# Expert weights split once into high and low parts and kept in DRAM; all gate/up tiles, then all of down

## The edit

The five pieces of 128 x 256 of each expert (three gate/up, two down) are split during the two dense stages and written to DRAM, high and low side by side (256 KB a piece). One tile of a dense stage splits two pieces, the next one. The expert stages load the split pieces straight into the tiles that the matmuls read, one buffer for each piece; the weight splits there are gone. The order of TensorE becomes all three gate/up tiles of the next turn, then all of down of this one.

```diff
+PIECE, PIECES = 256, 5
+SPLIT_STEPS = 2 * NCH * (T0 // 2)
+SPLIT_SIZES = (2, 1)
...
+                            sp.wait_ge(ex_low_done[b], n)
+                            sp.dma_start(ex_raw[b][:], expert_raw[b][n - 1]).then_inc(ex_in[b], 16)
...
+                def expert_high(n, b):
+                    act.wait_ge(ex_in[b], 16 * n)
+                    act.wait_ge(ex_stored[b], 16 * n)
+                    nc.scalar.activation(ex_split[b][:, :, 0], ex_raw[b][:], ACT.Copy).then_inc(ex_high_done[b], 1)
+
+                def expert_store(n, b):
+                    act.wait_ge(ex_low_done[b], n + 1)
+                    act.dma_start(expert_split[b][n - 1], ex_split[b][:].bitcast(F32)).then_inc(ex_stored[b], 16)
...
                     with act.Fori(0, pairs - 1) as h:
                         for b in range(2):
+                            expert_high(first + h, b)
                             values(first + h, b)
                             gu_high_part(first + h + 1, b)
+                            expert_store(first + h, b)
                     for b in range(2):
+                        expert_high(last, b)
                         values(last, b)
+                        expert_store(last, b)
+                for b in range(2):
+                    act.wait_ge(ex_stored[b], 16 * (NCH * (run + 1) * pairs + 1))
...
-                        product(first + h, 0)
-                        product(first + h, 1)
+                        for b in range(2):
+                            dve.wait_ge(ex_high_done[b], first + h + 1)
+                            nc.vector.tensor_tensor(ex_split[b][:, :, 1], ex_raw[b][:], ex_split[b][:, :, 0].bitcast(F32),
+                                                    ALU.subtract).then_inc(ex_low_done[b], 1)
+                            product(first + h, b)
...
-        gu_raw, gu_high, gu_low = ([sb(f"{name}{j}", [P, KT, P], dt) for j in range(3)] for name, dt in
-                                   (("gu_raw", F32), ("gu_high", F32R), ("gu_low", F32R)))
-        dn_raw = sb("dn_raw", [P, 2, 2, HID])
-        dn_high, dn_low = sb("dn_high", [P, 2, HID], F32R), sb("dn_low", [P, 2, HID], F32R)
+        gu = [sb(f"gu{j}", [P, 2, KT, P], F32R) for j in range(3)]
+        dn = [sb(f"dn{i}", [P, 2, HID], F32R) for i in range(2)]
...
-                        slot, landed = sp.snap(parity, min_val=0, max_val=1), None if alone else sp.snap(16 * before)
-                        for j in range(3):
-                            if not alone:
-                                sp.wait_ge(gu_split[j], n)
-                            sp.dma_start(gu_raw[j][:], w_gu[e, j]).then_inc(gu_in[j], 16)
+                        slot = sp.snap(parity, min_val=0, max_val=1)
+
+                        def piece(i, to, landed, freed):
+                            sp.wait_ge(freed, n)
+                            sp.dma_start(to.bitcast(F32), w_split[e, i]).then_inc(landed, 16)
+
+                        for j in range(2):
+                            piece(j, gu[j][:].rearrange("p i k z -> p i (k z)"), gu_in[j], gu_done[j])
                         if not alone:
-                            sp.wait_ge(w_in, landed)
+                            sp.wait_ge(w_in, 16 * before)
                             sp.wait_ge(weighted[1], n)
                         sp.dma_start(w_all[:, bass.ds(slot, 1)], w_rows[bass.ds(e, 1), c].to_broadcast([P, CH]).unsqueeze(1)
                                      ).then_inc(w_in, 16)
-                        if not alone:
-                            sp.wait_ge(dn_in, landed)
-                            sp.wait_ge(dn_split, n)
-                        sp.dma_start(dn_raw[:, bass.ds(slot, 1)], w_dn[bass.ds(e, 1)].rearrange("e p k h -> p e k h")
-                                     ).then_inc(dn_in, 16)
+                        piece(2, gu[2][:].rearrange("p i k z -> p i (k z)"), gu_in[2], gu_done[2])
+                        piece(3, dn[0][:], dn_in[0], down_done[0])
+                        piece(4, dn[1][:], dn_in[1], down_done[1])
...
+                        pool.wait_ge(weighted[1], n + 1)
...
-                    pool.wait_ge(dn_high_done, n + 1)
-                    pool.wait_ge(weighted[1], n + 2)
-                    nc.gpsimd.tensor_tensor(dn_low[:].unsqueeze(1), dn_raw[:, bass.ds(n & 1, 1)],
-                                            dn_high[:].bitcast(F32).unsqueeze(1), ALU.subtract).then_inc(dn_split, 1)
...
-                        pe.wait_ge(gu_split[j], n + 1)
+                        pe.wait_ge(gu_in[j], 16 * n)
                         pe.wait_ge(freed, n)
                         for kt in range(KT):
-                            w, w_low = gu_high[j][:, kt, 0:m], gu_low[j][:, kt, 0:m]
+                            w, w_low = gu[j][:, 0, kt, 0:m], gu[j][:, 1, kt, 0:m]
...
                 def down_head(n, start=False):
-                    pe.wait_ge(dn_split, n + 2)
+                    pe.wait_ge(dn_in[0], 16 * n)
                     pe.wait_ge(h_split[0], n + 1)
...
-                    gate_up(first + 1, c, (0, 1))
+                    gate_up(first + 1, c)
                     pe.wait_ge(y_added, c + C0)
                     down_head(first, start=True)
-                    gate_up(first + 1, c, (2,))
                     down_tail(first)
                     with pe.Fori(1, number - 1) as h:
-                        gate_up(first + h + 1, c, (0, 1))
+                        gate_up(first + h + 1, c)
                         down_head(first + h)
-                        gate_up(first + h + 1, c, (2,))
                         down_tail(first + h)
                     if c + 1 < NCH:
-                        gate_up(last + 1, c + 1, (0, 1))
+                        gate_up(last + 1, c + 1)
                     down_head(last)
-                    if c + 1 < NCH:
-                        gate_up(last + 1, c + 1, (2,))
                     down_tail(last, final=True)
...
-                def turn(n, more):
-                    gates(n, 0)
-                    if more:
-                        gu_high_part(n + 1, 0)
-                        gu_high_part(n + 1, 1)
-                    gates(n, 1)
-                    if more:
-                        gu_high_part(n + 1, 2)
-                    h_high_part(n, 0)
-                    act.wait_ge(dn_in, 16 * n)
-                    act.wait_ge(down_done[1], n)
-                    nc.scalar.activation(dn_high[:].unsqueeze(1), dn_raw[:, bass.ds(n & 1, 1)], ACT.Copy
-                                         ).then_inc(dn_high_done, 1)
-                    h_high_part(n, 1)
-
                 first, last = first_of(act, 0), last_of(act, NCH - 1)
                 act.wait_ge(cleared, 1 + run)
-                for j in range(3):
-                    gu_high_part(first, j)
-                with act.Fori(first, last) as n:
-                    turn(n, True)
-                turn(last, False)
+                with act.Fori(first, last + 1) as n:
+                    gates(n, 0)
+                    h_high_part(n, 0)
+                    gates(n, 1)
+                    h_high_part(n, 1)
...
-                def turn(n, more=True, added=None):
-                    if more:
-                        gu_low_part(n + 1, 0)
-                        gu_low_part(n + 1, 1)
+                def turn(n, added=None):
                     product(n, 0)
-                    if more:
-                        gu_low_part(n + 1, 2)
-                    product(n, 1)
                     if added:
                         add_chunk(*added)
                     h_low_part(n, 0)
+                    product(n, 1)
                     h_low_part(n, 1)
...
+    pieces = nc.dram_tensor("expert_split", [SPLIT_STEPS * sum(SPLIT_SIZES), P, 2, PIECE], F32, kind="Internal").ap()
+    a0, a1 = SPLIT_SIZES
+    by_step = pieces.rearrange("(n g) p i z -> n p g i z", g=a0 + a1)
+    split_out = [by_step[:, :, 0:a0], by_step[:, :, a0:]]
+    expert_split = pieces[0:EX * PIECES].rearrange("(e j) p i z -> e j p i z", j=PIECES)
```

More of the change, by code:

```diff
@@ L360, in _, with feed_forward @@
                         low_part(pool, c)
-def feed_forward(nc, k, tag, rows, w_gu, w_dn, func):
+def feed_forward(nc, k, tag, rows, w_gu, w_dn, func, expert_raw, expert_split):
     kind, pairs = "fp4", T0 // 2
@@ L393, in feed_forward @@
         y_added = k.sem(f"y_added_{kind}")
+        ex_raw = [ctx.enter_context(nc.sbuf_tensor(f"ex_raw{i}_{tag}", [P, z, PIECE], F32)) for i, z in enumerate(SPLIT_SIZES)]
+        ex_split = [ctx.enter_context(nc.sbuf_tensor(f"ex_split{i}_{tag}", [P, z, 2, PIECE], F32R))
+                    for i, z in enumerate(SPLIT_SIZES)]
+        ex_in, ex_high_done, ex_low_done, ex_stored = (sems(name) for name in
+                                                       ("ex_in", "ex_high_done", "ex_low_done", "ex_stored"))
         block = nc.Block()
@@ L398, in _ @@
             def _(sp):
+                k.prime(sp, ex_high_done, ex_low_done)
```

(46 more changed lines are left out.)

## What the kernel has to compute

```python
def _L1_ffn_ref(x, w_router, corr_bias, gate_w, up_w, down_w, sh_gate_w, sh_up_w, sh_down_w):
    ...
    combine = jnp.zeros((T, E), dtype=x.dtype).at[jnp.arange(T)[:, None], topk_idx].add(topk_w)
    g = jnp.einsum('th,ehm->etm', xf, gate_w)
    u = jnp.einsum('th,ehm->etm', xf, up_w)
    eo = jnp.einsum('etm,emh->eth', jax.nn.silu(g) * u, down_w)
    routed = jnp.einsum('te,eth->th', combine, eo)
    shared = jax.nn.silu(xf @ sh_gate_w) * (xf @ sh_up_w) @ sh_down_w
    return (routed + shared).reshape(b, s, h)
...
x = x + 0.5 * _L0_ffn_ref(_layernorm(x, axis=-1), ...)
x = x + _L0_attn_ref(_layernorm(x, axis=-1), ...)
x = x + 0.5 * _L0_ffn_ref(_layernorm(x, axis=-1), ...)
x = x + 0.5 * _L1_ffn_ref(_layernorm(x, axis=-1), ...)
x = x + _L1_attn_ref(_layernorm(x, axis=-1), ...)
x = x + 0.5 * _L1_ffn_ref(_layernorm(x, axis=-1), ...)
```

## The kernel as it stood

| | |
|---|---|
| median of 3 runs | 3288.45 us (3282.54 to 3293.88) |
| profiled execution | 3281.14 us, its span 3279.3 us |
| mean granted TensorE clock | 0.956 of full speed |
| busy share: PE, DVE, ACT, POOL | 84%, 65%, 61%, 36% |
| 3000 to 3100 us, inside the second expert stage: PE, DVE, ACT, POOL | 88.20, 83.53, 70.88, 51.52 us of 100 |
| the same stretch: DMA | 41% busy, 122 GB/s |
| turns in both expert stages, tiles in both dense stages | 127 and 128 |

### Its profile

The page is one execution under the profiler, slowest core; times in us unless marked ns, Lnnn a source line. Parts: engine busy times, 40 slices in busy tenths (PEclk is TensorE's granted clock), DMA queues, the critical chain, the costliest instruction groups (busy, mean ns, idle before and its releaser), DMA issues. The chain is left out here.

```text
span 3279.3 us, 51583 instructions
## 1 busy us (share of the span) xinstructions
PE 2751.8 (84%) x13056; PEld 2165.7 (66%) x13056; DVE 2139.0 (65%) x2937; ACT 2008.4 (61%) x3911; POOL 1164.8 (36%) x977
## 2 busy tenths in 40 slices
PE   0599979889887999488888879989899894888887
PEld 0477757777775777266666657768687672666665
DVE  9433358678673333588888747657475665888887
ACT  2366647667674665277777556666666552777775
POOL 5344412222233444155555331211313111555554
PEclk9899989999998999699999989999999996999999
DMA  5133211011011332144433220111112000434333
GB/s 161 56 92 92 86 34 37 27 32 34 26 35 56 91 91 69 30 120 123 123 119 121 74 69 26 52 38 35 54 32 63 27 22 27 123 119 122 121 122 113
DMA packets 177671, 237.40 MB, mean 72 GB/s; under 512 B 21405, under 2 KB 111645, under 8 KB 177181
## 3 DMA queue, kind: packets, MB, share of 16 engines
q1 hardware_dynamic: 175456, 230.64, 23.6%
q10 hardware_dynamic: 2176, 6.29, 0.5%
HBM read 227.91 MB, written 8.95 MB: 72 GB/s over the span
## 5 line engine op out<-in xcount | busy, mean ns | idle before, releaser
L615 POOL TENSOR_TENSOR acted_f<-acted_f,w_all_f 128x512 f32<-128x512 f32 x254 | 329.1, 1295 | 527.6 <-ACT acted_f L698 303.8
L735 DVE TENSOR_TENSOR gu_low_f<-gu_raw_f,gu_high_f 128x256 fp32r<-128x256 f32 x381 | 384.6, 1034 | 160.4 <-ACT gu_high_f L689 158.7
L1152 POOL TENSOR_TENSOR wi_low_a<-w_in_a,wi_high_a 128x256 fp32r<-128x256 f32 (+1 forms) x98 | 101.7, 1038 | 525.3 <-ACT wi_high_a L1391 525.3
L1422 ACT ACTIVATE probs_a<-probs_a,minus_peak_a 128x256 f32<-128x256 f32 (+1 forms) x512 | 239.2, 470 | 26.7 <-DVE minus_peak_a L1568 26.7
L1152 POOL TENSOR_TENSOR wo_low_a<-w_out_a,wo_high_a 128x256 fp32r<-128x256 f32 x128 | 120.7, 943 | 352.8 <-ACT wo_high_a L1396 352.8
L512 DVE TENSOR_TENSOR prod_f<-acted_f,banks 128x512 f32<-128x512 f32 x128 | 88.0, 688 | 227.7 <-ACT acted_f L491 227.7
L649 PE MATMUL bank<-h_high_f,dn_high_f 128*128 128x512 f32 x254 | 110.4, 435 | 119.4 <-DVE h_low_f L750 119.4
L640 PE MATMUL banks<-xn_low_f,gu_high_f 128*128 128x512 f32 x508 | 199.2, 392 | 0.0
L639 PE MATMUL banks<-xn_high_f,gu_high_f 128*128 128x512 f32 x508 | 198.9, 392 | 0.0
L641 PE MATMUL banks<-xn_high_f,gu_low_f 128*128 128x512 f32 x508 | 198.4, 391 | 0.0
L417 POOL TENSOR_TENSOR gu_low_f<-gu_raw_f,gu_high_f 128x512 fp32r<-128x512 f32 x128 | 171.7, 1343 | 73.2 <-ACT gu_high_f L481 73.2
(11 more groups left out here) (292 smaller groups left out, 8839.1 us busy)
## 6 DMA issues: line engine op xcount, KB each, us to landing
gu_raw_f<-in_ffn_gu SPq DMA_DIRECT2D x381, 128.0 KB, 2.0
gu_raw_f<-ffn_weights SPq DMA_DIRECT2D x128, 256.0 KB, 2.6
w_all_f<-combine_rows SPq DMA_DIRECT2D x127, 256.0 KB, 3.6
dn_raw_f<-in_ffn_down SPq DMA_DIRECT2D x127, 256.0 KB, 3.5
dn_raw_f<-ffn_weights SPq DMA_DIRECT2D x128, 128.0 KB, 2.0
w_out_a<-in_attn_o SPq DMA_DIRECT2D x128, 128.0 KB, 2.1
w_qk_a<-in_attn_qk SPq DMA_DIRECT2D x64, 256.0 KB, 2.6
w_in_a<-in_attn_q SPq DMA_DIRECT2D x66, 128.0 KB, 2.0
```

Source lines behind the costliest of these rows:

```text
L615: nc.gpsimd.tensor_tensor(acted[i][z].unsqueeze(1), acted[i][z].unsqueeze(1), w_all[z, bass.ds(n & 1, 1)], ALU.mult).then_inc(weighted[i], 1)
L735: nc.vector.tensor_tensor(gu_low[j][:], gu_raw[j][:], gu_high[j][:].bitcast(F32), ALU.subtract).then_inc(gu_split[j], 1)
L1152: nc.gpsimd.tensor_tensor(low, raw, high.bitcast(F32), ALU.subtract).then_inc(done, 1)
L1422: last = nc.scalar.activation(row, row, ACT.Exp, bias=minus_peak[b][:, i, s:s + 1], accum_out=total[b][:, i, s:s + 1])
```

## Forecast, written ahead of the run

The prediction took the in-order load queue to bound the expert stages: 376 us more there and 50 us more in the dense stages, on top of the kernel before, gave 3715 us, range 3590 to 3840 us.

## On the chip

The edit cost 26.4% of the run time.

| | before | after |
|---|---|---|
| median of 4 runs, us | 3291.16 (3282.54 to 3296.06) | 4157.32 (4157.28 to 4166.06) |
| span of the profiled execution, us | 3279.3 | 4155.7 |
| mean granted TensorE clock | 0.956 | 0.864 |

The ratio is 1.2642, with an interval of 1.2609 to 1.2675: 866 us more.

What follows compares the result with a forecast made beforehand.

Steps and rivals of the forecast that it cites:

- a whole load: Expert stages: TensorE stalls 4.0 us each turn for gate piece 0, queued behind the down pieces; 376 us over 127 turns.
- 0.23 us a matmul for all 28: Expert stages: matmuls follow each other every 0.23 us, so the 28 of a turn need 6.4 us of TensorE.
- The predicted turn: Expert stages: a turn of 10.4 us, 3.0 us more than the 7.44 us before the change.
- The gap: Expert stages: TensorE's stall of 4.0 us a turn between the last down matmul and gate piece 0.
- The issue of the last down piece: Expert stages, load queue: 0.35 us of each turn's stall goes to issuing this load.
- the landing: Expert stages: 2.6 us for 256 KB to land, and a guessed 0.5 us behind the down pieces in the queue.
- The 0.6 us guessed: Expert stages, load queue: 0.6 us of each stall for the semaphore, the loop and reading the next expert's number.
- The dense stages: Dense feed-forward stages: ScalarE's added copy and store issue cost 0.4 us on each of 128 tiles, 50 us.
- What was said of the splits: Expert stages: taking weight splits off VectorE, ScalarE and GpSimd would by itself bring a turn towards 6.4 us.

## Afterwards

### Why the prediction was right in its direction and main cause and 442 us short

**The main cause is the in-order load queue, and it was foreseen.** The prediction said that each turn would show a whole load, as the first gate piece of a later turn stands in the queue behind a down piece that is freed only by the last down matmul, and TensorE wants that gate piece next. TensorE waits for it 611.3 us in all, in 125 turns, 4.9 us each. With the down pieces alone issued one turn later in the queue, and every buffer and transfer kept, the kernel took 3544.4 us instead of 4157.3, 613 of the 866 us. With TensorE's old order of matmuls put back alone it took 4161.0 us, so that order is not the cause. The Trainium skill, in the page DMA: Bandwidth & Descriptors, section Anatomy of one DMA, says that the DMA engines don't wait on semaphores, and that a wait is made by the issuing sequencer before dispatch. By that, what stands behind a waiting load isn't even handed over, and the trace agrees: the queue stood for 8.7 us of a turn of 13.3 us on the buffer of the first down piece, and the gate piece, whose own buffer had long been free, was issued 1.34 us after the issue of the second down piece was over.

**The step that failed most: TensorE was taken to work at 0.23 us a matmul for all 28.** The predicted turn was 6.4 us of matmuls and 4.0 us of gap, with nothing for a slower clock behind the gap. After each gap about ten matmuls came every 0.43 us, which adds some 2 us to a turn, about 250 us in 127 turns and the largest part of the 442. In 840 us of the second expert stage the granted clock was 0.75, where before it was 1.00. So each gap was paid for twice: with 18 matmuls into an unused bank put into the gap, otherwise idle, the next real matmul came no sooner (5.15 us after the last down matmul, against 4.90), the matmuls after it kept to 0.23 us, and the kernel took 3984.2 us, 173 us less. The Trainium skill, in the page TensorE: Matmul & The Clock Gate, section What's actually happening, names two levels, 1.2 and 2.4 GHz, and an idle engine falls to the lower. An estimate from these two levels for 512 columns is 0.43 us or 0.21; the trace has 0.43 and 0.23, and the sums here use the measured ones.

**The gap was mis-sized, 4.0 us for 4.9.** The issue of the last down piece (0.35 predicted, 0.33 measured) was near, and the landing was put too high (3.1 us with the transfers in front, against 2.63 and 2.75 in two gaps of the second expert stage). The 0.6 us guessed for the semaphore, the loop of SyncE and the next expert's number was too little: the loop and the number took 1.34 us by themselves, and between two chunks a gap was 6.3 us. Over 127 turns 0.9 us is 114 us.

**The dense stages were mis-sized, 50 us for 127.6.** The prediction counted, for each tile on ScalarE, a copy and the issue of a store against 0.8 us of idle time. It missed that the copy at the head of the loop brings a table load of 1.28 us in each pair of tiles, 120 in all instead of 64; with the copies that is 139 us more of work. And it left out the wait for loads: the gate/up weights of the second tile of a pair stand in the queue behind the down weights of the first and the expert piece, and took 3.6 us to land instead of 2.6. A chain of this queue and ScalarE's work, read from the timeline, takes 10.66 us a pair, where before a pair took 8.16 us at the pace of TensorE. How much each part of it costs stays open, as no run isolated them. With the expert pieces fetched later in that queue, the kernel took 4152.8 us: in the first dense stage the wait for the gate/up weights fell from 35.5 to 14.1 us, and one of 18.8 us for the expert piece came in its place. The Trainium skill, in the page ScalarE: Activation LUTs, section What ACT_TABLE_LOAD costs, has 1283 ns for the load, which the trace shows to the ns, and a drain of some 1380 ns besides; the trace doesn't show that one, as the gate function starts 0.01 to 0.02 us after the load, and the measured 1.28 us is what counts here.

**What was said of the splits held, and was worth less than it looks.** The prediction said that taking the splits of weights off the expert stages would bring a turn towards 6.4 us. It did only once two things had been undone. With the down pieces issued later, turns took 8.5 us, longer than the 7.44 us of before, as ScalarE now did gate, high part, gate, high part, each high part waiting for the multiplication by the tokens' weights on GpSimd (1.3 us) and a product on VectorE (0.7 us), and then a table load. The prediction did not name this second limit. With ScalarE and VectorE back in their old order as well, turns took 6.5 us and the kernel 3280.1 us, a ratio to before of 0.9971 (0.9958 to 0.9984): the expert stages won 136 us and the dense stages gave back 129. That old order alone, without the later down pieces, gave 4156.9 us: the gap hides that chain altogether.

In sum: 744 us came in the expert stages and 128 in the dense ones, near the 866 measured; 376 and 50 were predicted. Of 5.9 us more a turn, the prediction had 3.0; the longer gap adds 0.9 and the slower matmuls some 2.0, which is what is left and what the trace shows.

### What to carry to other kernels

When tiles are loaded straight into the buffer that the matmuls read, write down for each load in an in-order queue which work frees it, and compare that with the order in which the consumer wants the loads. A load that the consumer wants next must not stand behind one that the consumer's own latest work frees. And after one limit is lifted, look for the next before the gain is counted: here a serial order on ScalarE, hidden behind the gap, was worth 264 us. If an idle gap on TensorE is as long as here (4.5 us), it is to be priced with the slower matmuls behind it.

### What the runs showed that I had not expected

- With a gap of 4.5 us in each turn, about ten matmuls a turn came at 0.43 us; in the kernel before, with gaps of some 0.7 to 1.0 us in each turn, the granted clock of the stage was 1.00. With the down pieces issued later and turns of 8.5 us it was 0.91.
- SyncE took 1.67 us from the start of one issue to the start of the next where its loop and one number read from memory lay between (1.34 us after the first was over), against 0.52 us within the same pass (0.85 us for two, each 0.33).
- Most of ScalarE's copies run without a table load of their own, yet the one ahead of the gate function at the head of the loop got one of 1283 ns.
- Extra matmuls that compute nothing made the kernel 173 us faster.
